# Source scores spread over the partitions by two transfers through memory instead of products with the identity

## The edit

The products with the identity and the four copies go. ScalarE, in step 0 of each pass, waits for the scores in `elr` and issues four transfers that write them as two lines of 625 numbers in a DRAM tensor, in runs of 4 bytes (two lines, each cut at partition 112). In step 1, behind the weight split of step 0, it waits for those transfers and issues two that read both lines back onto all 125 partitions of `el_rows`, 5,000 bytes each. VectorE waits for these instead of the copies, and so does the load of the feed-forward weights on SyncE's queue. TensorE keeps its waits for the freed banks in step 1.

```diff
--- before.py
+++ after.py
@@ -64,6 +64,8 @@
     NU = D // CH * KT
     FABS = 8
     DLOW = QUAD + 3
+
+    el_line = nc.dram_tensor("el_line", [2, N], f32).ap()
 
     ctx = ExitStack()
     with ctx:
@@ -210,7 +212,7 @@
         proj_done = sem("proj_done")
         z_hi_ready, z_used = sem("z_hi_ready"), sem("z_used")
         el = sem("el")
-        el_ps, el_free = sem("el_ps"), sem("el_free")
+        el_out, el_in = sem("el_out"), sem("el_in")
         st = sem("st")
         exps = sem("exps")
         pr = sem("pr")
@@ -333,7 +335,7 @@
                 load_quad(q, split=True)
 
             for s in range(2):
-                sp.wait_ge(el_ps, 2 * 2)
+                sp.wait_ge(el_in, 2 * 32)
                 sp.dma_start(f_raw[:, s, :], ffn_weights[s]).then_inc(f_in[s], 16)
             with sp.Fori(QA, NSTREAM // QUAD) as q:
                 load_quad(q)
@@ -555,11 +557,18 @@
 
             with act.Fori(0, 2) as j:
                 for g in range(2 * KT):
+                    if g == 0:
+                        act.wait_ge(el, j * (NT * ELS) + (NT * ELS + 1))
+                        for a in range(2):
+                            for lo, hi in ((0, P // 16 * 16), (P // 16 * 16, P)):
+                                act.dma_start(el_line[a].rearrange("(s p) -> p s", p=P)[lo:hi, :], elr[lo:hi, :, a],
+                                              allow_slow_non_contiguous=True).then_inc(el_out, 16)
+                    if g == EL_STEP:
+                        act.wait_ge(el_out, j * 64 + 64)
+                        for lo, hi in ((0, P // 16 * 16), (P // 16 * 16, P)):
+                            act.dma_start(el_rows[lo:hi].rearrange("p a n -> p (a n)"),
+                                          bass.AP(el_line.tensor, 0, [[0, hi - lo], [1, 2 * N]])).then_inc(el_in, 16)
                     if g == EL_STEP + 1:
-                        act.wait_ge(el_ps, j * 2 + 2)
-                        for a in range(2):
-                            act.activation(el_rows[:, a, :].rearrange("p (c q) -> p c q", q=P),
-                                           pt_ps[:P, a * NT:(a + 1) * NT, :P], ACT.Copy).then_inc(el_free, 1)
                         exps_of(0, j * UPS)
                     if g in UNIT_STEPS:
                         u = UNIT_STEPS.index(g)
@@ -1023,7 +1032,7 @@
 
             for j in range(2):
                 dve.wait_ge(up, 1)
-                dve.wait_ge(el_free, j * 2 + 2)
+                dve.wait_ge(el_in, (j + 1) * 32)
                 scores(0, j)
                 scores(1, j)
                 probs(0, j)
@@ -1401,17 +1410,8 @@
                     if g == EL_STEP:
                         pe.wait_ge(count_out, 8)
 
-                        pe.wait_ge(el, j * (NT * ELS) + (NT * ELS + 1))
-                        for a in range(2):
-                            if a == 0:
-                                pe.wait_ge(kv_free, j * 8 + 1)
-                            else:
-                                pe.wait_ge(agg_free, j * UPS + 1)
-                            for s in range(NT):
-                                last = pe.matmul(pt_ps[:P, a * NT + s, :P],
-                                                 elr[:, s, a:a + 1].broadcast_to([P, P]), ident[:P, :P],
-                                                 start=True, stop=True)
-                            last.then_inc(el_ps, 1)
+                        pe.wait_ge(kv_free, j * 8 + 1)
+                        pe.wait_ge(agg_free, j * UPS + 1)
                     if u is not None:
                         pe.wait_ge(pt_ready, un + 1)
                         pe.wait_ge(agg_free, un + 1)
```

## The program it belongs to

```python
def _L0_gnn_ref(h, W, a_l, a_r, src, dst):
    z = jnp.einsum('ni,hif->nhf', h, W)
    el = jnp.einsum('nhf,hf->nh', z, a_l)
    er = jnp.einsum('nhf,hf->nh', z, a_r)
    e = jax.nn.leaky_relu(el[src] + er[dst], 0.2)
    m = jax.ops.segment_max(e, dst, num_segments=N)
    ex = jnp.exp(e - m[dst])
    s = jax.ops.segment_sum(ex, dst, num_segments=N)
    alpha = ex / s[dst]
    out = jax.ops.segment_sum(alpha[:, :, None] * z[src], dst, num_segments=N)
    return out.reshape(N, HEADS * OUT_FEAT)

xn = _layernorm(x)
x = x + _L0_gnn_ref(xn, ...) + _L0_mix_ref(xn[None], w_qkv, w_o)[0]
x = x + _L0_ffn_ref(_layernorm(x)[None], ffn_weight, ffn_bias)[0]
```

## Where the time went without the edit

| | |
|---|---|
| time, three runs | 417.5 us median (416.92 to 418.83) |
| profiled execution | 417.47 us, span 415.7 us |
| TensorE products | 406.9 us busy, 98% |
| TensorE weight loads | 345.7 us, 83% |
| VectorE | 303.5 us, 73% |
| ScalarE | 203.5 us, 49% |
| GpSimd | 102.3 us, 25% |
| chain that ended last | TensorE 89%, VectorE 5%, transfers 2% |
| granted TensorE clock | 9 (90% or more) in all 40 slices |

### Its profile

How to read it: one execution, slowest core, us unless ns; L and a number is a source line. 1 busy time by engine, 2 the same in 40 slices (tenths; PEclk the granted TensorE clock), 3 DMA queues, 4 the chain that set the end, 5 groups by cost and what they waited for, 6 DMA issues and landing times.

```text
span 415.7 us, 7456 instructions
## 1 busy us (share of the span) xinstructions
PE 406.9 (98%) x2509; PEld 345.7 (83%) x2509; DVE 303.5 (73%) x859; ACT 203.5 (49%) x360; POOL 102.3 (25%) x113
## 2 busy tenths in 40 slices
PE   8989999999999999999999999999999999999996
PEld 5667877898888888888888888999999888888864
DVE  6998979981486899547666994296798477657695
ACT  3755847509466766724667667245434022212531
POOL 4501221201111111112111110468675002221130
PEclk9999999999999999999999999999999999999999
DMA  7973986722754444355736334548764200000025
GB/s 212 271 239 79 313 220 125 151 52 72 159 112 102 103 101 86 67 103 105 148 77 125 82 72 99 133 130 250 223 176 139 67 0 2 1 0 2 0 65 183
DMA packets 26226, 48.27 MB, mean 116 GB/s; under 512 B 3352, under 2 KB 3852, under 8 KB 26198
## 3 DMA queue, kind: packets, MB, share of 16 engines
q1 hardware_dynamic: 19458, 35.72, 29.6%
q0 software_dynamic: 6480, 11.80, 17.7%
q10 hardware_dynamic: 260, 0.38, 0.3%
HBM read 45.33 MB, written 2.56 MB: 115 GB/s over the span
## 4 chain that ended last, share of the span: by engine, by line
PE 89%; DVE 5%; DMA 2%; ACT 1%; issue 1%; SPq 1%; ACTq 0%; DVEq 0%
PE ps L1255 24%; PE ps L1256 24%; PE ps L1257 24%; PE ps L1578 4%; PE ps L1397 3%; PE ps L1376 2%; PE ps L1451 2%; DMA w_raw<-in_weights 2%; PE ps L1434 1%; PE ps L1411 1%; PE ps L1460 1%; PE ps L1281 1%; PE ps L1555 1%; DVE bn L842 1%; SPq L303 1%
## 5 line engine op out<-in xcount | busy, mean ns | idle before, releaser
L1255 PE MATMUL ps<-w_hi,act_hi 128*125 128x512 f32 x240 | 97.8, 408 | 1.2 <-POOL w_lo L381 0.5
L1256 PE MATMUL ps<-w_lo,act_hi 128*125 128x512 f32 x240 | 94.7, 395 | 0.0
L1257 PE MATMUL ps<-w_hi,act_lo 128*125 128x512 f32 x240 | 94.5, 394 | 0.0
L388 POOL DMA_DIRECT2D w_lo<-in_weights x45 | 39.1, 869 | 204.4 <-ACT w_lo L488 204.2
L423 ACT ACTIVATE w_hi<-w_raw 128x512 fp32r<-128x512 f32 x52 | 32.8, 631 | 54.7 <-PE ps L1257 51.2
L1255 PEld LDWEIGHTS ps<-w_hi,act_hi 128*125 128x125 f32 x240 | 44.5, 186 | 12.4 <-POOL w_lo L381 1.3
L1257 PEld LDWEIGHTS ps<-w_hi,act_lo 128*125 128x125 f32 x240 | 44.5, 185 | 11.4
L1256 PEld LDWEIGHTS ps<-w_lo,act_hi 128*125 128x125 f32 x240 | 44.5, 185 | 9.3
L1255 PE MATMUL ps<-act_hi,w_hi 128*128 128x312 f32 (+1 forms) x128 | 39.8, 311 | 0.0
L1256 PE MATMUL ps<-act_lo,w_hi 128*128 128x312 f32 (+1 forms) x128 | 39.1, 306 | 0.0
L1257 PE MATMUL ps<-act_hi,w_lo 128*128 128x312 f32 (+1 forms) x128 | 39.1, 306 | 0.0
(11 more groups left out here) (209 smaller groups left out, 840.2 us busy)
## 6 DMA issues: line engine op xcount, KB each, us to landing
w_raw<-in_weights SPq DMA_DIRECT2D x80, 256.0 KB, 2.9
w_lo<-in_weights POOLq DMA_DIRECT2D x45, 256.0 KB, 4.3
f_raw<-in_ffn_weights SPq DMA_DIRECT2D x20, 256.0 KB, 3.9
f_more<-in_ffn_weights SPq DMA_DIRECT2D x12, 256.0 KB, 6.9
x_sb<-in_x SPq DMA_DIRECT2D x5, 448.0 KB
out<-x_sb SPq DMA_DIRECT2D x9, 224.0 KB
alr_first<-in_a_lr SPq DMA_DIRECT2D x1, 448.0 KB
bias_sb<-in_bias SPq DMA_DIRECT2D x1, 448.0 KB
```

The costliest lines, as they stand in the source:

```text
L388: pool.dma_start(w_lo[:, n % QUAD, :], weights[n], accum_op=ALU.add).then_inc(lo_in[n % QUAD], 16)
L1255: pe.matmul(dst, a[0], b[0], start=first, stop=False)
L1256: pe.matmul(dst, a[0], b[1], start=False, stop=False)
L1257: return pe.matmul(dst, a[1], b[0], start=False, stop=last)
```

## Measured

The kernel now needs 2.7% more time.

The changed kernel took 429.13 us (median of 4 runs, 427.59 to 430.62) beside 417.21 us of the kernel before on the same chip: 11.92 us more, ratio 1.0267, 95% interval 1.024 to 1.0294. The profiled execution took 430.62 us, with a span of 428.8 us.

A forecast was written before the change was run, and what follows sets the result against it. TensorE was taken to bound the kernel, busy in nearly every slice. 417.5 - 4.4 us for the products + 1.2 to 2.5 us of waiting in the first pass gave about 415.0 us, range 412.8 to 419.0 us.

The forecast's parts named there:

- The gain: TensorE, both passes over j: removing twenty products with the identity in each saves 2.18 us per pass, 4.36 us in all.
- the way out to memory: ScalarE's queue, first pass: four issues end near 100.2 us, then 3.5 us for the writes in runs of 4 bytes.
- The way in: Reading 625 KB back into the rows takes 3.5 us with its issue, ending at 107.2 us in the first pass.
- The slack in the second pass: Scores complete at 180 us, chain ends near 192 us, TensorE needs prob at 195.8 us: the whole 2.2 us is kept.
- The way to the other side: Writes need 10 us, TensorE stands 8 and 3 us: 424 us at worst, 420 with half; slower by over 0.5% 0.20.
- weight splits held behind ScalarE's wait: Part of the slower case: ScalarE waits on the writes in order, with the weight splits behind it; no separate size.

## Afterwards

### Why the prediction was wrong

It forecast 415.0 us, within 412.8 to 419.0 us; the kernel took 429.13 us, 11.9 us slower than before instead of 2.5 us faster.

**The gain was read rightly.** The two groups of products with the identity held TensorE for 2.18 us each. With neither products nor transfers, the rows being filled once with zeros, the kernel took 412.59 us beside 417.22 us: 4.6 us less, where 4.4 us were forecast.

**The step that failed is the way out to memory.** ScalarE's queue was to write the 1,250 source scores to memory, wait, and read them back as rows. The prediction took 3.5 us, behind the four issues, for writing them in runs of 4 bytes, from the landing of ordinary weight loads (2.9 us for 256 KB, up to 6.9 us). Those move runs of 2 KB and are reads; nothing in the profile before was a small write to memory. Measured, the writes took 9.2 us behind the end of the issues in the first pass (96.39 to 105.57) and 7.3 us in the second (189.11 to 196.39). This is the main cause of the loss: TensorE stood 10.1 us in all for the attention weights `prob`, where it had stood 0.5 us. With as many numbers leaving in 125 runs of 40 bytes, through the same memory and back by the same reads, the kernel took 413.48 us beside 417.22 us; with the same 1,250 runs of 4 bytes aimed at SBUF, and the reads unchanged in shape, it took 413.48 us beside 418.13 us. In these runs only the 4-byte runs and memory together made the delay. The Trainium skill, "DMA: Bandwidth & Descriptors", section Specifications, says that transfers under 512 bytes make the DMA engine read, modify and write. The 4-byte runs fit that, but the 40-byte runs lie under it too and were on time, so the bound alone does not tell them apart; number and length of the runs changed together, and which of the two decides was not separated. The same page, section "Anatomy of one DMA — SWDGE (gpsimd) path", says of transfers issued by GpSimd that most of the fixed time of about 2 us is the target memory's write receipt, the heaviest for HBM. These writes were issued by ScalarE, and the trace of the second pass fits that in kind: packets ran until 190 us, nothing moved to 194 us, and they counted as landed at 196.4 us, so 6.4 us passed behind the last packets. What filled this time is not shown.

**The way in was undersized too.** 3.5 us with its issue were forecast for reading the rows back. From the first read's issue to VectorE's first work on them it was 7.2 us and 6.9 us in the two passes (105.57 to 112.81, 196.39 to 203.29), and 4.3 and 4.5 us with long runs. At 106 to 109 us the DMA engines were full at about 245 GB/s, with the weight loads that had been issued at 101.4 us and had moved nothing until 104 us. That these shared the engines with the reads is what the trace suggests: with 8-byte runs the writes landed early, weight loads were issued within 1 us behind the reads, and the way in still took 6.0 and 7.3 us. Against it stands that with SBUF as the target the loads were issued 0.9 us behind the reads in the first pass, and the way in was 4.6 us. No run separated it.

**The slack in the second pass was not enough.** The prediction had the chain end near 192 us, ahead of TensorE at 195.8 us, and the whole 2.2 us kept. By its own terms, 13.7 us from the first write's issue to the first `prob` (98.5 to 112.2), the end was 193.7 us, still ahead of TensorE. From complete scores to the first transpose it took 187.32 to 208.28, 21 us, where some 16 us were to be had, and TensorE stood for 4.1 us. In the first pass it stood for 5.5 us, where 1.2 to 2.5 us were forecast. One term went the other way: ScalarE's queue issued the writes from 94.6 us on, while its arithmetic still split z until 98.7 us, where the prediction had them issued from 98.5 us on.

**The clock was missing from the sum.** Behind 5.5 us of standing, TensorE's granted clock was 0.63 in the stretch 116 to 119 us and 0.50 in 119 to 122 us, the lower of its two levels (1.2 and 2.4 GHz), and it was lower again at 209 to 212 us. The Trainium skill, "TensorE: Matmul & The Clock Gate", Part 1, describes an idle array put at 1.2 GHz until it has been busy for some time, and the trace agrees in both passes. With twenty products of zeros in each wait the clock stayed up, and the kernel took 427.08 us beside 418.13 us, 9.0 us over before instead of 11.9 us. TensorE's products were busy 5.1 us longer than the same work at the full clock, and 2 to 3 us of that came back as time.

**The way to the other side had been named, but too small.** It put the writes at 10 us, near the 9.2 and 7.3 us that they took, had TensorE stand 8 us in the first pass and 3 us in the second, and gave 420 to 424 us; slower by over 0.5% had a chance of 0.20. TensorE stood 5.5 and 4.1 us for `prob`. That the sum of these, 9.6 us, comes near to 11 us is partly luck: the writes were issued 4 us earlier than it assumed, the way in took some 3.5 us more, and by its own terms the second wait was 4.4 us (193.7 + 6.5 - 195.8) and not 3. It left out the clock. It also left out that other transfers would come late: TensorE stood 1.7 us more for two weight transfers that ran behind the small writes and beside the reads. It stood for none with the 40-byte runs or with SBUF as the target, and 0.4 us with the 8-byte runs. Its other part, weight splits held behind ScalarE's wait, was not the cost: with the next split moved ahead of that wait the kernel took 431.82 us beside 417.22 us, and TensorE still stood 2.0 us for these transfers.

### What to carry to other kernels

Price a transfer by its runs and its target before its bytes: 5,000 bytes scattered to memory in 4-byte runs took 7 to 9 us behind their issue, where ordinary 256 KB loads take 3.0 us, and loads issued behind them came late as well. When a detour replaces work on the bounding engine, add up its whole chain against the slack before that engine's next need, and ask what the clock does if the sum comes out long. Here letting both numbers of a node leave together, in 625 runs of 8 bytes, turned the same idea from 429 us to 414.67 us beside 417.22 us.

### What the runs showed of the hardware

- From the first write's issue to the first read's issue, 1,250 runs of 4 bytes to memory took 11.0 and 9.1 us in the two passes, 625 runs of 8 bytes 6.0 and 3.4 us, and 125 runs of 40 bytes at most 4.3 and 2.0 us. In the second pass the time falls faster than the number of runs, in the first it does not.
- Behind the small writes other loads moved no data for a while: a weight load issued at 191.96 us saw no traffic until 194 us, and in the first pass loads issued at 101.4 us saw none at 102 to 104 us. In the kernel before, the load issued at 101.15 us moved data at 158 GB/s in 102 to 103 us, and with the small runs aimed at SBUF one issued at 101.19 us moved data at 210 GB/s in 101 to 102 us.
- The issue of small runs depends on the target: the same four transfers took 3.19 us to issue towards SBUF and 1.79 us towards memory. Why is not shown.
- Reading the rows with a stride of two cost VectorE nothing: 801 ns for a score, 800 ns without the stride.
